# The layer norm's shift taken through W1 once a layer

**Profiler page.** One profiled execution on the slowest core, in us unless ns is written; L12 is line 12 of the kernel. 1 busy time (PEld: TensorE's weight loads), 2 busy tenths in 40 slices (PEclk: granted clock), 3 DMA queues, 4 the chain that ended last, 5 costly groups with the idle time before them and its releaser, 6 DMA issues.

```text
span 284.2 us, 11579 instructions; the slowest of 8 cores (279.3 to 284.2 us)
## 1 busy us (share of the span) xinstructions
PE 246.5 (87%) x4993; PEld 151.9 (53%) x4993; DVE 200.4 (70%) x440; ACT 187.5 (66%) x380; POOL 145.2 (51%) x127
## 2 busy tenths in 40 slices
PE   6668896998769989987998899998798989989794
PEld 1445442255645566464473755736466564646673
DVE  0478646989624984976958788687886868659823
ACT  1373542894737759766767676876768686795285
POOL 3250060999915660692935929079290925646100
PEclk9675569999968999999999999999999999999998
DMA  5997000000700022160022600317013000220000
GB/s 127 359 300 267 2 0 3 1 2 5 222 5 2 2 76 57 29 224 2 3 76 80 223 5 4 110 45 222 6 54 91 16 3 6 74 79 2 5 5 14
DMA packets 14097, 19.97 MB, mean 70 GB/s; under 512 B 1696, under 2 KB 10464, under 8 KB 13920
## 3 DMA queue, kind: packets, MB, share of 16 engines
q1 hardware_dynamic: 13760, 19.07, 21.5%
q10 hardware_dynamic: 288, 0.17, 0.3%
HBM read 19.14 MB, written 0.10 MB: 68 GB/s over the span
## 4 chain that ended last, share of the span: by engine, by line
PE 61%; DVE 18%; ACT 10%; issue 6%; DMA 2%; POOL 1%; ACTq 0%; DVEq 0%; POOLq 0%
PE ps L798 15%; PE ps L816 7%; PE ps L872 6%; PE ps L926 6%; PE ps L890 6%; PE ps L746 5%; PE ps L844 3%; DVE xmax L1227 3%; PE ps L948 2%; DVE by_sin L1343 2%; DMA in_a<-pack_a 2%; PE ps L721 2%; ACT L1160 2%; DVE ffn_in L1414 2%; ACT raw L1110 1%
## 5 line engine op out<-in xcount | busy, mean ns | idle before, releaser
L609 POOL TENSOR_TENSOR by_cos<-raw,rot_cos 128x512 f32<-128x512 f32 x41 | 51.9, 1278 | 50.4 <-ACT raw L1065 50.3
L798 PE MATMUL ps<-w_qkv,xs 128*32 128x512 f32 (+1 forms) x656 | 65.0, 504 | 5.8 <-DVE by_sin L1343 1.8
L618 POOL TENSOR_TENSOR by_sin<-by_sin,by_cos 128x512 f32<-128x512 f32 x41 | 51.7, 1279 | 0.6
L1065 ACT COPY raw<-ps 128x512 f32<-128x512 f32 x41 | 23.9, 583 | 16.5 <-PE ps L798 16.1
L798 PEld LDWEIGHTS ps<-w_qkv,xs 128*32 128x32 f32 x656 | 17.4, 110 | 32.2 <-issue 14.4
L624 POOL TENSOR_TENSOR raw<-raw,rinv_high 128x384 f32<-128x384 f32 (+2 forms) x13 | 10.8, 828 | 44.2 <-DVE ps L1377 44.2
L1343 DVE TENSOR_TENSOR by_sin<-ps,rot_sin 128x512 f32<-128x512 f32 x41 | 27.8, 682 | 6.9 <-ACT raw L1065 6.5
L1352 DVE SCALAR_TENSOR_TENSOR by_sin<-ps,by_sin 128x512 f32<-128x512 f32 x41 | 27.3, 688 | 5.0 <-POOL by_sin L618 2.5
L1104 ACT COPY qkT<-ps 128x512 f32<-128x512 f32 x41 | 23.5, 582 | 10.8 <-PE ps L816 10.5
L1331 DVE TENSOR_REDUCE ps<-squares 128x8 f32<-128x512 f32 x41 | 26.5, 681 | 0.2 <-ACT squares L1085 0.2
L816 PE MATMUL ps<-in_a,by_sin 128*128 128x128 f32 x164 | 24.8, 283 | 1.8 <-ACT qkT L1104 1.1
(11 more groups left out here) (131 smaller groups left out, 420.1 us busy)
## 6 DMA issues: line engine op xcount, KB each, us to landing
w_qkv<-Wqkv SPq DMA_DIRECT2D x18, 512.0 KB, 6.7
w_o<-Wo SPq DMA_DIRECT2D x6, 512.0 KB, 4.0
in_c<-pack_c SPq DMA_DIRECT2D x1, 2048.0 KB, 13.9
w<-W SPq DMA_DIRECT2D x6, 341.0 KB, 3.4
w<-W SPq DMA_DIRECT2D x6, 192.0 KB, 3.2
in_w<-pack_w SPq DMA_DIRECT2D x1, 384.0 KB, 8.4
in_a<-pack_a SPq DMA_DIRECT2D x1, 320.0 KB, 6.6
in_w<-pack_w SPq DMA_DIRECT2D x1, 256.0 KB, 7.6
```

The costliest lines, as they stand in the source:

```text
L609: nc.gpsimd.tensor_tensor(by_cos[:, slot].rearrange("p (k h d) -> p k h d", k=2, d=HDIM), raw[:, slot].rearrange("p (k h d) -> p k h d", k ...
L618: nc.gpsimd.tensor_tensor(by_sin[:, slot], by_sin[:, slot], by_cos[:, slot], ALU.add).then_inc(rot_done.sem, 1)
L798: mm = nc.tensor.matmul(ps[WIN * q:WIN * q + WIN, FILL[n % 2], width * i:width * i + width], xs[:, WIN * slot:WIN * slot + WIN], weights[: ...
```

**Old kernel.**

| what | value |
| --- | --- |
| median of 3 executions | 286.72 us (286.31 to 288.57) |
| the profiled execution | 286.31 us |
| its span on the slowest core | 284.2 us (all cores 279.3 to 284.2) |
| TensorE matmul, busy | 246.5 us, 87% |
| TensorE weight load, busy | 151.9 us, 53% |
| VectorE, busy | 200.4 us, 70% |
| ScalarE, busy | 187.5 us, 66% |
| GpSimd, busy | 145.2 us, 51% |
| mean granted TensorE clock, this core | 0.937 |

**Task.**

```python
def shift_tokens(t):
    a, s = jnp.split(t, 2, -1)
    s = jnp.pad(s, ((0, 0), (1, 0), (0, 0)))[:, :-1]
    return jnp.concatenate([a, s], -1)

def ffn_layer(x, g, bln, W1, b1, W2, b2):
    mu = x.mean(-1, keepdims=True)
    var = ((x - mu) ** 2).mean(-1, keepdims=True)
    xn = (x - mu) / jnp.sqrt(var + 1e-05) * g + bln
    hg = xn @ W1 + b1
    a, gate = jnp.split(hg, 2, -1)
    return a * jax.nn.gelu(gate, approximate=False) @ W2 + b2
...
for i in range(DEPTH):      # DEPTH = 6, DIM = 128, W1 is 128 x 682
    x = attn_layer(shift_tokens(x), Wqkv[i], q_scale[i], k_scale[i], Wo[i]) + x
    x = ffn_layer(shift_tokens(x), ln_g[i], ln_b[i], W1[i], b1[i], W2[i], b2[i]) + x
```

**Modification.** The layer norm's `bln` no longer enters `ffn_in`: `normalise` multiplies the centred residual by the gain and the reciprocal deviation in one instruction. Once a layer, in its first group, six matmuls after `variance` multiply the six column blocks of W1 by the one column `bln`, into six columns of PSUM, and VectorE adds them to b1 in two instructions, for the tile `bias`; GELU and the product take their bias from there. A float32 matmul runs as two passes, as all those of the kernel, so these are 72 passes in all. The order of the work on each engine is the same; the planned times, which only give that order, are new and left out below. The zeros are now 90, the spacers 86.

```diff
-ZEROS = {("fill", (0, 0), 1): 1, ("fill", (0, 1), 1): 2, ("fill", (0, 1), 2): 2, ("fill", (0, 1), 3): 2,
-         ("fill", (1, 1), 2): 6, ("fill", (1, 1), 7): 1, ("fill", (1, 2), 3): 5, ("fill", (1, 2), 4): 1,
-         ("fill", (2, 1), 2): 1, ("fill", (2, 2), 3): 1, ("fill", (3, 1), 0): 5, ("fill", (3, 1), 4): 1,
-         ("fill", (3, 2), 0): 4, ("fill", (3, 2), 3): 2, ("fill", (4, 1), 0): 1, ("fill", (4, 2), 0): 3,
-         ("fill", (5, 1), 0): 5, ("turn_qk", (3, 1), 1): 1, ("turn_qk", (3, 2), 1): 1, ("turn_qk", (4, 2), 0): 1,
-         ("turn_qk", (4, 2), 2): 1, ("turn_qk", (5, 2), 0): 1, ("turn_qk", (5, 2), 1): 2, ("turn_qk", (5, 2), 2): 6,
-         ("scores", (5, 1), 0): 2, ("values", (1, 1), 0): 1, ("values", (1, 2), 0): 2, ("values", (2, 2), 0): 1,
-         ("values", (4, 2), 0): 2, ("values", (5, 1), 0): 6, ("centre", (0, 0), 0): 1, ("centre", (3, 1), 0): 1,
-         ("variance", (0, 0), 0): 1, ("variance", (1, 1), 0): 1, ("variance", (2, 1), 0): 2, ("down", (0, 1), 0): 2,
-         ("down", (1, 2), 0): 1, ("down", (5, 1), 0): 2}
-SPACERS = dict(zip(SEQUENCE, [31, 12, 14, 0, 0, 19, 14, 21, 23, 13, 3, 5, 0]))
+ZEROS = {("fill", (0, 0), 0): 1, ("fill", (0, 1), 1): 2, ("fill", (0, 1), 2): 2, ("fill", (0, 1), 3): 2,
+         ("fill", (1, 1), 2): 6, ("fill", (1, 1), 5): 1, ("fill", (1, 1), 7): 1, ("fill", (1, 2), 3): 5,
+         ("fill", (2, 1), 4): 1, ("fill", (2, 2), 3): 1, ("fill", (2, 2), 4): 1, ("fill", (3, 1), 0): 5,
+         ("fill", (3, 2), 0): 4, ("fill", (4, 1), 0): 2, ("fill", (4, 1), 1): 1, ("fill", (4, 1), 3): 2,
+         ("fill", (4, 1), 4): 1, ("fill", (4, 2), 0): 1, ("fill", (5, 1), 0): 2, ("turn_qk", (0, 1), 2): 1,
+         ("turn_qk", (1, 1), 3): 1, ("turn_qk", (2, 1), 0): 1, ("turn_qk", (2, 1), 3): 3, ("turn_qk", (3, 2), 1): 3,
+         ("turn_qk", (3, 2), 2): 2, ("turn_qk", (5, 2), 2): 3, ("scores", (2, 2), 0): 1, ("scores", (4, 2), 0): 1,
+         ("values", (1, 1), 0): 1, ("values", (4, 1), 0): 1, ("values", (5, 1), 0): 5, ("centre", (0, 2), 0): 1,
+         ("centre", (2, 2), 0): 2, ("centre", (4, 1), 0): 3, ("variance", (0, 0), 0): 2, ("variance", (1, 2), 0): 2,
+         ("variance", (2, 1), 0): 3, ("variance", (2, 2), 0): 1, ("variance", (3, 2), 0): 2, ("gate", (0, 2), 0): 2,
+         ("gate", (2, 2), 0): 1, ("gate", (5, 2), 0): 2, ("down", (0, 1), 0): 2, ("down", (2, 2), 0): 2,
+         ("down", (3, 1), 0): 1}
+SPACERS = dict(zip(SEQUENCE, [28, 10, 12, 0, 4, 20, 0, 12, 0, 0, 0, 0, 0]))
 ...
@@ -352,7 +355,7 @@
         centred2 = sb("centred2", [P, 2, P])
         log_var = sb("log_var", [P, 2, P])
         rstd = sb("rstd", [P, 2, P])
-        normed = sb("normed", [P, 2, P])
+        bias = sb("bias", [P, 2, 2 * NCH])
         ffn_in = sb("ffn_in", [P, 2, P])
         gelu = sb("gelu", [P, 2, NCH, P])
         hidden = gelu
@@ -399,6 +402,7 @@
 
         T_Y, T_X1, T_VAR = 0, P, 2 * P
         T_NORM2, T_INV, T_RINV = 400, 440, 496
+        T_BIAS = 384
 
         a_loaded, b_loaded, c_loaded, m_loaded = sem("a_loaded"), sem("b_loaded"), sem("c_loaded"), sem("m_loaded")
         w_q_loaded, w_x_loaded, mask_built = sem("w_q_loaded"), sem("w_x_loaded"), sem("mask_built")
@@ -446,7 +450,8 @@
         x1c_mm, squared_x1, var_mm = signal("x1c_mm", "centre"), signal("squared_x1", "square_x1"), signal("var_mm", "variance")
         means_set = sem("means_set")
         log_var_done, rstd_done = signal("log_var_done", "deviation"), signal("rstd_done", "deviation")
-        normed_done, ffnin_done = signal("normed_done", "normalise"), signal("ffnin_done", "normalise")
+        ffnin_done = signal("ffnin_done", "normalise")
+        bias_mm, bias_done = sem("bias_mm"), sem("bias_done")
         gate_mm, up_mm = signal("gate_mm", "gate"), signal("up_mm", "up")
         gelu_done, hid_done, down_mm = signal("gelu_done", "gelus"), signal("hid_done", "inner"), signal("down_mm", "down")
         fin_mm, fin_done, stored = sem("fin_mm"), sem("fin_done"), sem("stored")
@@ -458,6 +463,9 @@
         def wait_layer(engine, signal, layer):
 
             engine.wait_ge(signal.sem, max(signal.after((layer, g)) for g in range(3) if ASKED.get((layer, g))))
+
+        def first_of_layer(at):
+            return at[1] == min(g for layer, g in FILLED if layer == at[0])
 
         def tile_cols(t):
             return slice(P * t, P * t + P)
@@ -913,6 +921,15 @@
                 wait(pe, squared_x1, at)
                 nc.tensor.matmul(ps[:, ATT[SET[at]][0], T_VAR:T_VAR + n], mean[:], centred2[:, SET[at], 0:n], start=True, stop=True)\
                     .then_inc(var_mm.sem, 1)
+                if first_of_layer(at):
+                    pe.wait_ge(lcol_loaded[at[0] % 2], 16 * (at[0] // 2 + 1))
+                    pe.wait_ge(w1_loaded, 16 * (at[0] + 1))
+                    for i in range(2 * NCH):
+                        f0, fs = CHUNKS[i % NCH]
+                        f = FFN * (i // NCH) + f0
+                        mm = nc.tensor.matmul(ps[0:fs, ATT[SET[at]][1], T_BIAS + i:T_BIAS + i + 1], w_1[:, f:f + fs],
+                                              column(at[0], LN_B), start=True, stop=True)
+                    mm.then_inc(bias_mm, 1)
 
             def gate_or_up(at, up):
 
@@ -920,6 +937,8 @@
                 if not up:
                     zeros("gate", at, 0, ATT[SET[at]][1])
                 wait(pe, ffnin_done, at)
+                if up and first_of_layer(at):
+                    pe.wait_ge(bias_done, 2 * (at[0] + 1))
                 pe.wait_ge(w1_loaded, 16 * (at[0] + 1))
                 for j, (f0, fs) in enumerate(CHUNKS):
                     f = f0 if up else FFN + f0
@@ -1153,8 +1172,9 @@
 
                 n, fs = tokens(at)[1], CHUNKS[j][1]
                 wait(act, gate_mm, at)
+                act.wait_ge(bias_done, 2 * (at[0] + 1))
                 nc.scalar.activation(gelu[0:fs, SET[at], j, 0:n], ps[0:fs, ATT[SET[at]][0], P * j:P * j + n], ACT.Gelu,
-                                     bias=column(at[0], B_FGATE + j)[0:fs]).then_inc(gelu_done.sem, 1)
+                                     bias=bias[0:fs, at[0] % 2, NCH + j:NCH + j + 1]).then_inc(gelu_done.sem, 1)
 
             def load_exp(at, _):
                 nc.scalar.preload_act_table_set("natural_log_exp_and_others")
@@ -1405,23 +1425,30 @@
 
             def normalise(at, _):
 
-                n, s, bank = tokens(at)[1], SET[at], ATT[SET[at]][0]
+                layer, n, s, bank = at[0], tokens(at)[1], SET[at], ATT[SET[at]][0]
+                dve.wait_ge(lcol_loaded[layer % 2], 16 * (layer // 2 + 1))
                 wait(dve, rstd_done, at)
-                nc.vector.tensor_tensor(normed[:, s, 0:n], ps[:, bank, T_X1:T_X1 + n], rstd[:, s, 0:n], ALU.mult)\
-                    .then_inc(normed_done.sem, 1)
-                dve.wait_ge(lcol_loaded[at[0] % 2], 16 * (at[0] // 2 + 1))
-                wait(dve, normed_done, at)
-                nc.vector.tensor_scalar(ffn_in[:, s, 0:n], normed[:, s, 0:n], column(at[0], LN_G), column(at[0], LN_B),
-                                        ALU.mult, ALU.add).then_inc(ffnin_done.sem, 1)
+                nc.vector.scalar_tensor_tensor(ffn_in[:, s, 0:n], ps[:, bank, T_X1:T_X1 + n], column(layer, LN_G), rstd[:, s, 0:n],
+                                               ALU.mult, ALU.mult).then_inc(ffnin_done.sem, 1)
+                if first_of_layer(at):
+                    dve.wait_ge(bias_mm, layer + 1)
+                    chunks = lambda tile: tile.rearrange("p (w j) -> p w j", j=NCH)
+                    shift_in, given = chunks(ps[:, ATT[s][1], T_BIAS:T_BIAS + 2 * NCH]), chunks(lcol[:, layer % 2, B_UP:B_UP + 2 * NCH])
+                    total, rest = chunks(bias[:, layer % 2, :]), CHUNKS[-1][1]
+                    nc.vector.tensor_tensor(total[:, :, 0:NCH - 1], shift_in[:, :, 0:NCH - 1], given[:, :, 0:NCH - 1], ALU.add)\
+                        .then_inc(bias_done, 1)
+                    nc.vector.tensor_tensor(total[0:rest, :, NCH - 1:NCH], shift_in[0:rest, :, NCH - 1:NCH], given[0:rest, :, NCH - 1:NCH],
+                                            ALU.add).then_inc(bias_done, 1)
 
             def inner(at, j):
 
                 n, s, fs = tokens(at)[1], SET[at], CHUNKS[j][1]
                 if j == 0:
+                    dve.wait_ge(bias_done, 2 * (at[0] + 1))
                     wait(dve, up_mm, at)
                 wait(dve, gelu_done, at, j)
                 nc.vector.scalar_tensor_tensor(hidden[0:fs, s, j, 0:n], ps[0:fs, ATT[s][1], P * j:P * j + n],
-                                               column(at[0], B_UP + j)[0:fs], gelu[0:fs, s, j, 0:n], ALU.add, ALU.mult)\
+                                               bias[0:fs, at[0] % 2, j:j + 1], gelu[0:fs, s, j, 0:n], ALU.add, ALU.mult)\
                     .then_inc(hid_done.sem, 1)
 
             def new_x(at, _):
```

(147 more changed lines are left out.)

14 lines of the change are left out of this document (removed), and 32 rows, old and new, of the table WHEN.

**Effect.** The kernel now needs 5.4% more time.

The kernel after the change took 303.68 us in the median of 12 executions (300.01 to 312.06), the kernel before 287.68 us in the same series (12 executions). The ratio is 1.054, with a 95% interval of 1.049 to 1.059: 16 us slower. In some executions the cores of one die run at a lower clock, whatever the kernel: ratios leave these out, while medians and extremes hold all, which is why two kernels can lie closer by their ratios than by their medians, and the kernel with moved spacers has too few left for one.

What follows compares the result with a forecast made beforehand. It took TensorE's fixed list of work to set the pace in the layers, with 61% of the chain that ended last. The terms 8.1 - 3.1 - 1.5 = 3.5 us more gave 290.2 us, range 286.3 to 294.5.

Steps and rivals of the forecast that it cites:

- The step that failed: In TensorE's list: 69 spacers removed where it waits for the product anyway, 9 zeros added in similar gaps; nothing for both.
- The term of the bias matmuls: On TensorE: 72 added passes, 12 in each layer, at 1.35 us a layer, 8.1 us in all.
- The 1.5 us of cover: Part of the bias matmuls' time hides in waits right behind the variance matmul and later waits for other engines: 1.5 us.
- The term of normalise: On VectorE: second instruction removed 13 times; wins 2.7 us of TensorE's waits plus about 0.4 us in the last group: 3.1 us.
- the 3.5 us forecast: Whole kernel: net time added by the change, 8.1 - 3.1 - 1.5 = 3.5 us more.

**Why the prediction was wrong.**

The forecast was 290.2 us, at most 294.5; the time is 303.7 us. The main cause of the outcome is where the blocks of TensorE's code now begin. With nothing altered after the change but the counts of spacers, 72 for 86, so that the work stands again where it stood in the instruction list, the kernel took 293.8 us: 9.8 of the 16 us were gone. Moving 30 spacers, 1 us of work, from layer 3 to layer 1 in a kernel with all the work of the change and the places of before took it from 293.7 back to 303.3 us.

- The step that failed: "The 69 spacers taken out stood where TensorE waits for the product anyway, the 9 zeros added go into similar gaps: nothing for both". It priced a spacer (a one-column matmul without use for the result) by its own time and not by what it does to the instructions behind it. Blocks of TensorE's code are loaded at fixed places of the list, and when the engine comes to the end of what it has, it stands. Before the change, 2.8 us of such stops a core fell in spacers, and 1.4 us elsewhere; after it, 2.0 and 6.4. They now lie mostly in the scores, whose 96 passes take 1.17 us, and in the output projection, right behind the values' 128 passes in 1.53 us. Nowhere else in the layers are instructions used up faster; that this decides where a stop falls is argued and not tested. The profile showed the stops before: TensorE's largest idle time without a releaser, 5.2 us, stood at the spacers. It was taken for waiting for the product, which it was not. For the 9 zeros the runs leave at most some 3 us: with the zeros of before the kernel was 1.4% slower than before, with those of after 2.3%.
- How 9.8 us come about is known in part. The mean span of the eight cores fell by 7.5 us, from 296.6 to 289.1; stops outside spacers make up 4.4 us of it (6.4 to 2.0), and the half-speed stretches, 13.4 us a core after the change and 11.1 with the spacers altered, at most 1.2 us. The other 2 us were not measured by themselves. The metric is the slowest core, whose span lies 5.3 us above that mean after the change and 2.4 us with the spacers altered; that is the rest. It goes with the stops, which differ from core to core: after the change the core with most of them (8.2 us) has the longest span, 301.9 us, and the one with the fewest (5.2 us) the shortest, 293.1 us.
- The term of the bias matmuls, 8.1 us less 1.5 us hidden in waits: their own time was 8.40 us, 1.25 to 1.72 a layer, so one column indeed costs nearly what 64 do. But with small passes in their stead, which leave the shift out and are some 5 us less of matmul time, the kernel got only 0.9% faster where the work stood in the list as after the change (2.6 us, with longer stops) and 0.5% where it stood as before (1.3 us). The 1.5 us of cover was too little.
- The term of normalise, 3.1 us won: the instruction takes 317 ns for 588 in two, the long cases of up to 1,459 ns are gone, and the waits of TensorE's matmuls for its result fell from 2.7 us on the slowest core to none. With the two-instruction form put back in the kernel with small passes it took 304.3 us for 302.1: about 2.2 us, within the runs' uncertainty of what was forecast.
- With both halves of the change in good places 293.7 to 293.8 us were measured, inside the range of the forecast, but that agreement would have been luck: it is 1.4 to 2.3% slower than before, 4.0 to 6.7 us for the 3.5 us forecast, and its parts are others. The bias matmuls cost about 1.3 us of it, and normalise gives about 2.2 us back. A kernel with small passes and neither the matmuls' time nor the second instruction took 290.3 us, 0.9% or 2.7 us over before; this part stays open.

**What to carry to other kernels.**

On an engine with thousands of instructions in a fixed list, every added or removed instruction moves the places at which code is loaded, for all the work behind it. Here 30 moved one-column matmuls were worth 9.6 us of 294. So when a change adds instructions, compare the idle time that waits for nothing, line by line, before and after; if it went from filler to dense needed work, put the later work back in its place in the list by taking filler out, and only then judge the change itself. In these runs the stops that came with the change stood in or right behind dense strings of short matmuls. That slower matmuls are safe is not shown: with the places of before, up to 2.4 us of a stop stood in the middle of the up matmuls, shortly behind the scores. Nor is it shown what a stop in the filler costs.

**What the runs showed that was not expected.**

- In the kernels before and after the change a stop ended 1.2 to 1.6 us after the end of the instruction transfer. After the change the transfers took 0.9 to 2.2 us (median 1.0), and 1.44 us for the one shown above, while weight loads kept the DMA engines busy for 94% of the window.
- Around the 2.46 us stop TensorE's clock fell to 1.2 GHz: granted clock 1.00 before, 0.53 in the 6 us behind it. Eight turns took 1.97 us there for 1.23 us. Of the eight stops of over 2 us after the change seven had a half-speed stretch that began between 1.2 us before TensorE resumed and 2.5 us after; one of 2.18 us had none.
- Where TensorE stopped for 0.5 us or more, the transfer of its instructions had begun 4.0 us (median of the 32 on six cores after the change) after it passed the block boundary before; at the 158 boundaries without a stop, 1.2 us. Why is open.
- Taking useful matmul time out can lengthen the stops: 8.8 us outside spacers with small passes for 6.4 us with real ones.
- Twelve float32 passes with one moving column and 128 or 85 weight columns took 1.25 to 1.31 us at the full clock; with 64 columns 1.41 us.
- VectorE's multiply and add from SBUF with two scalars took 329 to 1,459 ns for one shape, 128x96; the one that reads PSUM never passed 351 ns.
